# Weighted layer norms of a graph network as two DVE operations a tile

## What was changed

In weighted rounds DVE computes each tile by two `scalar_tensor_tensor` operations: (x - mean) * weight row, then (that * 1/deviation) + bias row, with mean and 1/deviation as columns of one number a partition. ACT keeps the roots alone, the GpSimd block is gone, and so is DVE's wait for GpSimd's additions ahead of the statistics of round 1. In round 1 DVE also adds `x_again` itself for all ten tiles. The plain norms stay as they are.

```diff
-                    if r > 0:
-                        dve.wait_ge(added, (r - 1) * by_pool + min(z, by_pool))
                     for t in tiles:
                         for h in range(2):
                             last = dve.bn_stats(stats[:, t, h, :], x[:, t, h * HALF:(h + 1) * HALF])
...
+                dve.wait_ge(scales_made, 2 * r + 2)
                 if r == 1:
                     dve.wait_ge(rows_in, 32)
+                    for i in range(2):
+                        dve.wait_ge(loaded[i], 16 * (i + 1))
                 for t in range(NT):
-                    dve.wait_ge(normalised, r * NT + t + 1)
-                    weigh = dve.tensor_tensor(dst[:, t, :], dst[:, t, :], w[:, :], ALU.mult)
-                    if t < by_pool:
-                        weigh.then_inc(weighed, 1)
-                        continue
-                    step(weigh)
-                    step(dve.tensor_tensor(dst[:, t, :], dst[:, t, :], b[:, :], ALU.add))
+                    step(dve.scalar_tensor_tensor(out=dst[:, t, :], in0=x[:, t, :], scalar=mv[:, t, 0:1], in1=w[:, :],
+                                                  op0=ALU.subtract, op1=ALU.mult))
+                    step(dve.scalar_tensor_tensor(out=dst[:, t, :], in0=dst[:, t, :], scalar=rstd[:, t:t + 1], in1=b[:, :],
+                                                  op0=ALU.mult, op1=ALU.add))
                     if r == 1:
                         step(dve.tensor_tensor(dst[:, t, :], dst[:, t, :], also[2][:, t, :], ALU.add))
...
-                    for t in tiles:
+                    for t in tiles if w is None else ():
                         act.activation(dst[:, t, :], x[:, t, :], ACT.Identity, bias=less[:, t:t + 1])\
                            .then_inc(centred, 1)
...
-                    for t in tiles:
+                    for t in tiles if w is None else ():
                         act.wait_ge(centred, r * NT + t + 1)
                         act.activation(dst[:, t, :], dst[:, t, :], ACT.Copy, scale=rstd[:, t:t + 1])\
                            .then_inc(normalised, 1)
-
-        @block.gpsimd
-        def _(pool):
-            ...
-                    for t in range(by_pool):
-                        pool.tensor_tensor(also[2][:, t, :], also[2][:, t, :], b[:, :], ALU.add).then_inc(summed, 1)
-                    pool.wait_ge(summed, by_pool)
-                for t in range(by_pool):
-                    pool.wait_ge(weighed, r * by_pool + t + 1)
-                    more = b[:, :] if r == 0 else also[2][:, t, :]
-                    pool.tensor_tensor(dst[:, t, :], dst[:, t, :], more, ALU.add).then_inc(added, 1)
```

More of the change, by code:

```diff
@@ L220, in _ @@
                     continue
+                dve.wait_ge(scales_made, 2 * r + 2)
                 if r == 1:
                     dve.wait_ge(rows_in, 32)
+                    for i in range(2):
+                        dve.wait_ge(loaded[i], 16 * (i + 1))
                 for t in range(NT):
-                    dve.wait_ge(normalised, r * NT + t + 1)
-                    weigh = dve.tensor_tensor(dst[:, t, :], dst[:, t, :], w[:, :], ALU.mult)
-                    if t < by_pool:
-                        weigh.then_inc(weighed, 1)
-                        continue
-                    step(weigh)
-                    step(dve.tensor_tensor(dst[:, t, :], dst[:, t, :], b[:, :], ALU.add))
+                    step(dve.scalar_tensor_tensor(out=dst[:, t, :], in0=x[:, t, :], scalar=mv[:, t, 0:1], in1=w[:, :],
+                                                  op0=ALU.subtract, op1=ALU.mult))
+                    step(dve.scalar_tensor_tensor(out=dst[:, t, :], in0=dst[:, t, :], scalar=rstd[:, t:t + 1], in1=b[:, :],
+                                                  op0=ALU.mult, op1=ALU.add))
                     if r == 1:
-                        if t == by_pool:
-                            for i in range(2):
-                                dve.wait_ge(loaded[i], 16 * (i + 1))
                         step(dve.tensor_tensor(dst[:, t, :], dst[:, t, :], also[2][:, t, :], ALU.add))
```

## The program it belongs to

```python
def layer_norm(x, w, b):
    mu = jnp.mean(x, axis=-1, keepdims=True)
    var = jnp.mean(jnp.square(x - mu), axis=-1, keepdims=True)
    return (x - mu) * jax.lax.rsqrt(var + LN_EPS) * w + b
h = x
for l in range(L):                       # L = 2
    h_new = gatv2_layer(h, Wsrc[l], bsrc[l], Wdst[l], bdst[l], attn[l], src, dst)
    h = layer_norm(h_new + h, ln_w[l], ln_b[l])
return layer_norm(h, on_w, on_b)
...
x = x + _L0_gnn_ref(_layernorm(x, axis=-1), ...)
x = x + _L0_ffn_ref(_layernorm(x, axis=-1)[None], ...)[0]
```

## Where the time went without the edit

| | |
|---|---|
| time, median of three | 2952.34 us |
| the profiled execution: its own time, its span | 2951.19 us, 2949.5 us |
| busy over the span: TensorE, DVE, ACT, GpSimd | 2448.2, 1854.4, 1267.1, 1030.9 us |
| mean granted TensorE clock | 0.917 |
| `ln0`, 899.3 to 922.7 us: DVE, ACT, GpSimd busy | 22.47, 12.21, 14.86 us of 23.40 |
| `ln1` round 0, 1772.9 to 1805.1 us: DVE, ACT, GpSimd busy | 31.32, 12.15, 29.70 us of 32.20 |
| statistics of round 1, 1805.1 to 1816.8 us: DVE busy | 11.25 us of 11.70 |
| `ln1` round 1, 1816.8 to 1844.2 us: DVE, ACT, GpSimd busy | 26.27, 12.12, 14.79 us of 27.40 |
| TensorE busy in these four stretches | 0 |

### Its profile

How to read it: one execution, slowest core, us unless ns; L and a number is a source line. 1 busy time by engine, 2 the same in 40 slices (tenths; PEclk the granted TensorE clock), 3 DMA queues, 4 the chain that set the end, 5 groups by cost and what they waited for, 6 DMA issues and landing times. The chain is left out here.

```text
span 2949.5 us, 49637 instructions
## 1 busy us (share of the span) xinstructions
PE 2448.2 (83%) x8560; PEld 1360.7 (46%) x8561; DVE 1854.4 (63%) x7099; ACT 1267.1 (43%) x4233; POOL 1030.9 (35%) x1203
## 2 busy tenths in 40 slices
PE   4998999579954989999489940559889999999995
PEld 2554555245532545555255520525445555555552
DVE  5888999879986559999779989352212222222221
ACT  1008999568862009999478854200000000000000
POOL 0105666367732015666277716032012111111210
PEclk9999999789986999999799975569999999999997
DMA  4007888378842017888288940321172354244223
GB/s 144 25 26 257 264 267 264 112 249 305 305 144 86 28 66 254 263 265 263 72 293 305 306 139 23 137 104 55 37 262 46 75 159 141 43 130 119 53 43 74
DMA packets 139488, 457.30 MB, mean 155 GB/s; under 512 B 21169, under 2 KB 45138, under 8 KB 139342
## 3 DMA queue, kind: packets, MB, share of 16 engines
q0 software_dynamic: 70976, 329.00, 35.9%
q1 hardware_dynamic: 68450, 127.65, 13.1%
HBM read 422.16 MB, written 38.40 MB: 156 GB/s over the span
## 5 line engine op out<-in xcount | busy, mean ns | idle before, releaser
L929 POOL DMA_INDIRECT lg_hse<-hs_table,src_columns x368 | 354.4, 963 | 445.9 <-POOLq L786 302.5
L1283 PE MATMUL ag_ps<-ag_msg,ag_oh 128*128 128x388 f32 x1472 | 485.2, 493 | 24.2 <-ACT ag_msg L1298 24.2
L1027 PE MATMUL lg_ps<-hd_parts,lg_ohT 128*128 x2208 | 439.2, 329 | 48.5 <-ACT lg_ohT L1075 27.2
L1298 ACT ACTIVATE ag_msg<-ag_hse,logits 128x96 f32<-128x96 f32 x1472 | 411.1, 364 | 97.1 <-DMA ag_hse<-hs_table,src_columns 88.8
L929 POOL DMA_INDIRECT ag_hse<-hs_table,src_columns x368 | 366.4, 996 | 172.4 <-issue 108.7
L1127 DVE CUSTOM_DVE_ANT_0 lg_tt<-lg_tt,lg_arow 128x96 f32<-128x96 f32 x2208 | 409.4, 249 | 0.0
L1283 PEld LDWEIGHTS ag_ps<-ag_msg,ag_oh 128*128 128x128 f32 x1472 | 282.0, 192 | 226.9 <-issue 29.9
L1027 PEld LDWEIGHTS lg_ps<-hd_parts,lg_ohT 128*128 128x128 bf16 x2208 | 208.7, 97 | 308.3 <-issue 191.8
L2027 ACT ACTIVATE routed_su<-routed_su 128x512 f32<-128x512 f32 x46 | 29.0, 631 | 706.5 <-DVE routed_su L2071 706.5
L1031 PE MATMUL lg_ps<-lg_hse,ident 128*128 128x388 f32 x736 | 300.7, 490 | 0.0
L1945 PE MATMUL routed_psG<-Wg,routed_xT 128*128 x552 | 251.1, 605 | 11.6 <-DMA bias_rows<-in_L_ffn_bd_dram 5.9
(11 more groups left out here) (362 smaller groups left out, 3434.4 us busy)
## 6 DMA issues: line engine op xcount, KB each, us to landing
lg_dstrow<-sorted_dst SPq DMA_DIRECT2D x184, 128.0 KB, 4.8
Wu<-in_L_ffn_Wu_dram SPq DMA_DIRECT2D x9, 1536.0 KB, 10.7
Wg<-in_L_ffn_Wg_dram SPq DMA_DIRECT2D x9, 1536.0 KB, 14.2
Wd<-in_L_ffn_Wd_dram SPq DMA_DIRECT2D x9, 1536.0 KB, 17.2
hs_table<-proj_row SPq DMA_DIRECT2D x20, 388.0 KB, 2.3
lg_hse<-hs_table,src_columns POOLq DMA_INDIRECT x368, 5.1
ag_hse<-hs_table,src_columns POOLq DMA_INDIRECT x368, 4.6
Wd<-in_L_gnn_Wdst_dram SPq DMA_DIRECT2D x2, 2304.0 KB, 8.5
```

The costliest lines, as they stand in the source:

```text
L929: self.pool.indirect_dma_start(self.hse[:, k, j, :], None, self.K.hs_tab, bass.IndirectOffsetOnAxis(ap=self.K.srccol[:, 2 * n + j:2 * n + ...
L1027: last = pe.matmul(ps[q][j][:, a, 0:HW], ohT[:, k % ONEHOT_SLOTS, j * P:(j + 1) * P], K.hdp[:, bass.ds(b, 1), part_, a * HW:(a + 1) * HW], ...
L1283: last = pe.matmul(ps[k][:, a, 0:HW], oh[:, k, j, :], msg[:, k, j, a * HW:(a + 1) * HW], start=(j == 0), stop=(j == 1))
L1298: last = act.activation(msg[:, k, 1, at:at + HD], hse[:, k, 1, at:at + HD], ACT.Copy, scale=K.lg[:, bass.ds(n, 1), H + h:H + h + 1].rearra ...
```

## Timing with the edit

Change in run time: -0.46%.

| | before | after |
|---|---|---|
| median of the first six runs each | 2951.86 us (2950.10 to 2953.46) | 2937.87 us (2933.76 to 2943.74) |
| ratio, 95% interval | | 0.9954 (0.9940 to 0.9968) |
| the profiled execution: its own time, its span | 2951.19, 2949.5 us | 2934.60, 2932.9 us |
| weighted part of `ln0` | 23.3 us | 21.1 us |
| `ln1` round 0 | 32.2 us | 21.1 us |

The kernel is faster by 14.0 us of 2951.86 in the medians. The six times after are spread more widely than those before: three lie between 2933.8 and 2934.8 us, three between 2940.9 and 2943.7. Routing, the last row of the table, is the stage behind the plain norm in which TensorE transposes the normed nodes and multiplies them by the gate weights of the mixture-of-experts layer; the logits are the products.

The account below looks back on a forecast made before the run. DVE was taken to bound the weighted rounds, with TensorE standing still. Gains of 2.5 and 11.4 us less a loss of 3.4 gave 10.5, taken as 11.3, hence 2941 us; range 2936 to 2945.5 us.

Parts of the forecast that it names:

- DVE's last operation in each block sets when the next stage begins: All three weighted rounds: TensorE stands still there, so what DVE saves reaches the end of the kernel.
- undisturbed price: Weighted rounds: without GpSimd, plain DVE operations over 128x768 take 0.96 us, not 2.44 or about 2.03 on average; fused estimated 1.04.
- a relative that reads PSUM: Same operation with a column scalar, reading PSUM: 1.014 us, neighbours 0.04 us apart; basis for 1.04 us per fused operation.
- the sum: Weighted norm parts: first norm gains 2.5 us, last norm's round 0 gains 11.4, round 1 loses 3.4; together 10.5 us.
- a case with fused operations as short as plain ones at 0.96 us: Weighted rounds: fused operations at the plain 0.96 us would make the gain 13 to 14 us; 11.3 was taken.
- case to the other side: Weighted rounds: two SBUF column scalars make fused operations 1.4 us, forty cost 14 us more, kernel near 2956 us; slower: 0.02.
- A shift of TensorE's clock "by a few us": Behind the norm blocks, which start earlier: TensorE's granted clock could shift, moving the time by a few us.

## Looking back

### Why the forecast came out, and which of its steps were off

The main cause of the gain is that GpSimd no longer lengthens DVE's operations. While GpSimd adds, a DVE operation over 128x768 with two tensors from SBUF takes 2.44 us; with GpSimd silent it takes 0.96, or 1.02 in the fused form. This was shown from both sides. With GpSimd's share given to DVE and nothing fused, the three weighted parts fell from 82.9 to 71.4 us together and the kernel took 2934.2 us against 2953.0. With twelve GpSimd additions, whose result nothing uses, put beside the fused operations, twelve of these grew to 2.44 us, the round took 38.1 us instead of 21.1, and the kernel 2960.2 us. The Trainium skill, "SBUF — State Buffer", section "Who interferes with whom", says that a DVE instruction with two SBUF inputs contends with a GpSimd instruction that reads SBUF; the trace agrees, 2.44 against 1.02 us.

This accounts for the norms, which became 9.7 us shorter. The medians fell by 14.0 us in the first six executions of each kernel and by 10.3 in a later session. Part of the surplus is TensorE's clock in routing, a stage that was not edited: 6.2 us in one profile of the changed kernel, nothing in the other.

The points of the forecast:

- The forecast said that DVE's last operation in each block sets when the next stage begins. That was right: TensorE stood still in all three parts, and with ten additions of DVE (9.9 us) put behind the last round, routing still began 21.9 us after DVE's last operation and the median rose from 2941.6 us, over eleven executions, to 2950.6.
- It said that all operations would fall to their undisturbed price. That was right: the plain additions took 0.96 us and every fused operation 1.02.
- It put the fused operation at 1.04 us from one start to the next, from a relative that reads PSUM. It measured 1.05. Hence the first norm gained 2.2 us (forecast 2.5), the first round of the last norm 11.1 (11.4), and the second round lost 3.6 (3.4): 9.7 us where the sum said 10.5.
- From that sum the forecast went up to 11.3, towards a case with fused operations as short as plain ones at 0.96 us. This step was wrong: a fused operation with a column as its scalar is 0.06 us longer than a plain one. Two of them per tile take 2.11 us from start to start, a plain product and a plain addition 1.99. Over thirty tiles that is 3.6 us more, against 0.6 to 0.7 us in each of the three parts that DVE no longer waits for ACT's first tile. So the fusing itself cost about 1.8 us, and what it relieved was ACT, which was not the limit.
- The forecast's case to the other side, fused operations of 1.4 us, did not come: they took 1.02. It was also priced too low, for forty fused operations at 14 us; sixty run, which would have cost 21.6 us over the 1.04 and put the kernel near 2963 us.
- A shift of TensorE's clock "by a few us" was put only into the range and at nothing in the sum. It is the term that was most off: in one profile of the changed kernel TensorE ran nearly 7 us of routing at 2.4 GHz and routing took 31.4 us, in another it stayed at 1.2 GHz and routing took 37.7 us. Between these two executions, 2934.6 and 2943.4 us, that is 6.2 of 8.8 us. The median of 2937.9 us in the first six executions lies in the gap between three times near 2934, below the forecast's range of 2936 to 2945.5, and three from 2941 to 2944; in five later ones it was 2942.7 us. That the forecast of 2941 us lies between the two medians is in part luck: without the clock's share the norms alone would give about 2942.

What brings the faster stretch in routing stays open. Three of four profiles without GpSimd in the norms have it and none of four with it. No execution of the kernel before comes near the time that it would give, about 2946 us: the lowest of 24 is 2950.1 us. So it goes with the change, but neither the moment at which routing begins nor TensorE's idle time before it explains it. With routing begun 2.1 us later than in the kernel before, and TensorE idle for 141.4 us before it, it appeared; the same changed kernel, idle for 131.5 us both times, had it once and once not. The Trainium skill, "TensorE: Matmul & The Clock Gate", section "What's actually happening", calls the point at which the clock rises variable from run to run of the same kernel. The two profiles of the changed kernel differ by more than the point: in one the clock rose in routing, in the other it did not rise at all.

### What to carry to other kernels

Before sharing elementwise work between DVE and GpSimd, read DVE's length per operation in the stretch. In the first norm here each GpSimd addition spared DVE an operation of 0.96 us and lengthened another from 0.96 to 2.44, a loss where DVE set the end. Only the last round gained by GpSimd (27.4 us before, 31.0 after), since there one GpSimd addition stood for two of DVE's; it had been prepared by six GpSimd additions in the round before, which lengthened six DVE operations there by 1.48 us each, 8.9 us in all. Count what fusing saves on the limiting engine: here two fused operations in place of two plain ones saved no pass on DVE and cost 0.12 us a tile. When a profile gains more than the stretches that were edited, compare the granted clock in the others and profile the same program again.

### What the runs showed of the hardware that was not expected

- A fused DVE operation that began 0.11 us before GpSimd's first addition kept its full speed (1.02 us); only those begun after it were long. Both engines then ran at the same beat: DVE operations 2.47 us apart, twelve GpSimd additions in 29.76 us, one every 2.48.
- A two-tensor operation with a column of numbers as its scalar takes 1.02 us over 128x768, the plain two-tensor one 0.96, the fused one with an immediate also 0.96. The last is from the end of each graph layer in the kernel before, by its table of lines:

```profile
L1391 DVE SCALAR_TENSOR_TENSOR h<-up_o,h 128x768 f32<-128x768 f32 x20 | 19.2, 958 | 0.7
```

- In routing TensorE reached 2.4 GHz in three of eight profiles and fell back to 1.2 GHz with its work going on unbroken: in the first profile of the changed kernel it was busy for all of the 7.00 us at a mean of 0.96, and for 20.45 of 20.50 us behind the fall.
